# Cross attention: one loop over all head pairs, keys made in turned form, outputs split a pair later, values in two lumps

**Profiler page.** One profiled execution on the slowest core, in us unless ns is written; L12 is line 12 of the kernel. 1 busy time (PEld: TensorE's weight loads), 2 busy tenths in 40 slices (PEclk: granted clock), 3 DMA queues, 4 the chain that ended last, 5 costly groups with the idle time before them and its releaser, 6 DMA issues. The chain is left out here.

```text
span 3063.8 us, 53816 instructions
## 1 busy us (share of the span) xinstructions
PE 2815.1 (92%) x18280; PEld 1988.2 (65%) x18280; DVE 2197.7 (72%) x3383; ACT 1399.8 (46%) x2015; POOL 1597.7 (52%) x1053
## 2 busy tenths in 40 slices
PE   8999999969999999999999999999999969899996
PEld 6888888854654654554554554555455449899996
DVE  4555555558688688778778778778778774488886
ACT  3222222245544554554554554554554532366665
POOL 3222222217547547546546646645645616477885
PEclk9999999989999999999999999999999989999998
DMA  9000000020010010010010010010010024388886
GB/s 268 16 16 15 16 15 16 15 62 1 1 36 1 1 36 1 1 36 1 1 36 1 1 36 1 1 36 1 1 36 1 1 83 156 125 221 224 230 236 183
DMA packets 135358, 165.76 MB, mean 54 GB/s; under 512 B 14992, under 2 KB 105360, under 8 KB 135056
## 3 DMA queue, kind: packets, MB, share of 16 engines
q1 hardware_dynamic: 110752, 132.72, 13.5%
q0 software_dynamic: 14304, 18.75, 3.5%
q10 hardware_dynamic: 10000, 10.38, 1.4%
HBM read 115.92 MB, written 45.90 MB: 53 GB/s over the span
## 5 line engine op out<-in xcount | busy, mean ns | idle before, releaser
L813 POOL TENSOR_SCALAR raw<-raw 128x1024 f32<-128x1024 f32 x416 | 683.2, 1642 | 157.2 <-ACT raw L1058 131.8
L1058 ACT ACTIVATE raw<-b_ps 128x1024 f32<-128x1024 f32 x416 | 410.7, 1021 | 331.6 <-PE b_ps L836 323.6
L950 PE MATMUL b_ps<-raw 128*64 128x512 f32 x1664 | 427.7, 615 | 51.9 <-POOL raw L813 51.2
L1206 DVE TENSOR_TENSOR b_acc<-b_acc,raw 128x1024 f32<-128x1024 f32 x304 | 419.6, 1380 | 68.7 <-POOL raw L813 56.8
L800 POOL TENSOR_TENSOR b_knat<-raw,b_knat 128x512 fp32r<-128x512 f32 x128 | 165.2, 1291 | 426.2 <-ACT b_knat L1014 426.2
L1666 PE MATMUL c_ps<-c_xT_l,c_w_h 128*128 128x256 f32 x1504 | 307.6, 288 | 0.5 <-DVEq L1908 0.5
L950 PEld LDWEIGHTS b_ps<-raw 128*64 128x64 f32 x1664 | 95.4, 135 | 276.7 <-POOL raw L813 162.8
L836 PE MATMUL b_ps<-b_QH,b_KT_h 64*128 64x512 f32 x1024 | 235.5, 456 | 24.1 <-ACT raw L1058 24.1
L836 PEld LDWEIGHTS b_ps<-b_QH,b_KT_h 64*128 64x128 f32 x1024 | 96.9, 185 | 238.9 <-issue 185.9
L1179 DVE RECIPROCAL b_r<-b_ps 128x128 f32<-128x128 f32 x256 | 238.5, 942 | 16.7 <-PE b_ps L856 16.7
L1666 PEld LDWEIGHTS c_ps<-c_xT_l,c_w_h 128*128 128x128 f32 x1504 | 245.6, 194 | 1.8 <-DVEq L1908 0.7
(11 more groups left out here) (265 smaller groups left out, 7358.8 us busy)
## 6 DMA issues: line engine op xcount, KB each, us to landing
c_raw<-in_L_ffn_W_dram SPq DMA_DIRECT2D x117, 512.0 KB, 5.8
xs<-zeros ACTq DMA_DIRECT2D x1, 10140.0 KB, 54.6
c_xg<-xs SPq DMA_DIRECT2D x39, 260.0 KB, 6.7
b_rows<-in_ctx_dram SPq DMA_DIRECT2D x9, 1024.0 KB, 6.0
a_xt<-in_x_dram SPq DMA_DIRECT2D x72, 64.0 KB, 2.2
b_rows<-x SPq DMA_DIRECT2D x9, 512.0 KB, 5.3
x<-a_x1t SPq DMA_DIRECT2D x64, 64.0 KB, 1.9
b_x<-x SPq DMA_DIRECT2D x8, 512.0 KB, 5.0
```

The costliest lines, as they stand in the source:

```text
L813: pool.tensor_scalar(pr, pr, HI, LO, ALU.min, ALU.max).then_inc(clipped, 1)
L950: mm = pe.matmul(bank(key)[hh * HD:(hh + 1) * HD, :], V[:, t, (2 * p + hh) * HD:(2 * p + hh + 1) * HD], place(unit(p, j, a))[:, hh * B:(hh ...
L1058: ins = act.activation(place(unit(p, j, a)), both(key), ACT.Exp, scale=SCALE)
L1206: dve.tensor_tensor(total, total, pr, ALU.add).then_inc(acc_ready, 1)
```

**Timings so far.**

| what | value |
|---|---|
| median of 3 runs | 3085.69 us |
| profiled execution, its span | 3065.52 us, 3063.8 us |
| PE busy | 2815.1 us (92%) |
| DVE busy | 2197.7 us (72%) |
| POOL busy | 1597.7 us (52%) |
| ACT busy | 1399.8 us (46%) |
| mean granted TensorE clock | 0.976 |

**Reference program.**

```python
lat = layer_norm(latents, ln_lat_g, ln_lat_b)          # (8, 512, 256)
ctx = layer_norm(context, ln_ctx_g, ln_ctx_b)          # (8, 1024, 256)
q = (lat @ Wq).reshape(b, n, HEADS, DHEAD).transpose(0, 2, 1, 3)
kv = ctx @ Wkv
k, v = jnp.split(kv, 2, axis=-1)
# k and v to (b, heads, s, 64) likewise
k = apply_rope(k, cos[None, None], sin[None, None])    # [k1*cos - k2*sin, k2*cos + k1*sin]
attn = jnp.einsum('bhnd,bhsd->bhns', q, k) * 64 ** -0.5
attn = jnp.clip(attn, -11.0, 11.0)
attn = jax.nn.softmax(attn, axis=-1)
out = jnp.einsum('bhns,bhsd->bhnd', attn, v)
out = out.transpose(0, 2, 1, 3).reshape(b, n, INNER)
return out @ Wo + bo
# then x = layernorm(x + result)
```

**Modification.**

- One unrolled loop over the 64 pairs of all batches takes the place of the loop over batches with two groups. What is not attention is put between its steps: in each pair's first step (and third) a lump of products for the next pair or group.
- Keys are made per pair with the dimension on the partitions (weights as the stationary side, 512 context rows as the moving one), in two halves, so that no transposes of keys are left. Cos and sin are turned at the start. For the rotation VectorE multiplies by cos and by sin, four DMAs swap blocks of 32 partitions of the second product, and VectorE adds it. ScalarE and GpSimd split the result.
- Values of a group are made in the pairs around its beginning, by two to four tiles in a lump.
- The sum is inverted through a transpose of 32x32 blocks, a reciprocal of 16 columns and a second such transpose. The outputs of a pair are scaled one pair later and split two pairs later; a group's projection comes in the second pair of the next group.
- Normalising rows moves from VectorE to ScalarE.

```diff
+        def lump(n, j):
+
+            b, m = divmod(n, PAIRS)
+            g, p = divmod(n, PG)
+            key = [("k", n + 1, j // 2)] if n + 1 < ALL else []
+            if j == 0:
+                query = [("q", n + 1)] if n + 1 < ALL else []
+                jobs = key + ([("v", g, 4), ("v", g, 5)] if p == 0 else []) + query
+                if m == PAIRS - 2 and b + 1 < S:
+                    jobs += [("cx", b + 1, 0), ("cx", b + 1, 1), ("lx", b + 1, 0), ("lx", b + 1, 1)]
+                return jobs
+            if p == 0:
+                return [("v", g, 6), ("v", g, 7)] + key
+            if p == 1 and g:
+                return key + [("y", g - 1, 0), ("y", g - 1, 1)]
+            if p == PG - 1 and n + 1 < ALL:
+                return [("v", g + 1, 0), ("v", g + 1, 1)] + key + [("v", g + 1, 2), ("v", g + 1, 3)]
+            if m == PAIRS - 2 and b + 1 < S:
+                return key + [("cx", b + 1, 2), ("cx", b + 1, 3)]
+            return key
...
+                def swap(n, half):
+
+                    wait_drained(sp, ("k", n, half))
+                    for q in range(4):
+                        src = q + 1 - 2 * (q % 2)
+                        sp.dma_start(swap_to[32 * q:32 * q + 32, :], swap_from[32 * src:32 * src + 32, :]
+                                     ).then_inc(swapped, 16)
...
+                    terms = [u for k in range(KD) for u in three_terms(
+                        wk[0][:, k * INNER + c0:k * INNER + c0 + P], wk[1][:, k * INNER + c0:k * INNER + c0 + P],
+                        cT[0][:, k, cols], cT[1][:, k, cols])]
+                    mm = product(pe, key, terms, bank(key))
...
-                    def k_turn(g, t):
-                        pe.wait_ge(knat_ready, b * (2 * CT) + (g * CT + t + 1))
-                        for a in range(2):
-                            key = ("kt", g, t, a)
-                            wait_free(pe, key, b)
-                            for p in range(PG):
-                                at = a * PG + p
-                                mm = pe.transpose(bank(key)[:, p * P:(p + 1) * P].bitcast(F32R),
-                                                  knat[:, t % 2, at * P:(at + 1) * P], identr[:, :])
-                            fill(key, mm)
...
+                scores(pe, 0, 0)
+                for n in range(ALL):
+                    for j in range(4):
+                        if j < 3:
+                            scores(pe, n, j + 1)
+                        elif n + 1 < ALL:
+                            scores(pe, n + 1, 0)
+                        if j % 2 == 0:
+                            for key in lump(n, j):
+                                job(pe, key)
+                        values(pe, n, j)
+                        if j == 0 and n:
+                            sums(pe, n - 1)
...
+                def k_parts(n, half):
+
+                    key = ("k", n, half)
+                    cols = slice(half * HALF, (half + 1) * HALF)
+                    wait_filled(dve, key)
+                    if 2 * n + half:
+                        dve.wait_ge(k_ready, 2 * n + half)
+                    dve.tensor_tensor(turned[:, :], bank(key), cosT[:, cols], ALU.mult)
+                    drain(key, dve.tensor_tensor(swap_from[:, :], bank(key), sinT[:, cols], ALU.mult))
+
+                def k_turned(n, half):
+                    dve.wait_ge(swapped, 64 * (2 * n + half + 1))
+                    wait_drained(dve, ("k", n, half))
+                    dve.tensor_tensor(turned[:, :], turned[:, :], swap_to[:, :], ALU.add).then_inc(rotated, 1)
...
+                def sum_turned(n):
+
+                    key = ("sum", n)
+                    wait_filled(dve, key)
+                    if n:
+                        wait_drained(dve, ("o", n - 1))
+                    drain(key, dve.transpose(r[:, :], bank(key)))
+                    wait_drained(dve, key)
+                    link(dve.reciprocal(rc[:, :], r[:, :].rearrange("p (n c) -> p n c", c=32)[:, :, 0]))
+
+                def inverse(n):
+                    link(dve.transpose(r[:, :].rearrange("p (n c) -> p n c", c=32),
+                                       rc[:, :].unsqueeze(2).broadcast_to([P, B // 32, 32])))
...
+                for n in range(ALL):
+                    b, m = divmod(n, PAIRS)
+                    g, p = divmod(n, PG)
+                    more, next_b = n + 1 < ALL, b + 1 < S
+                    for j in range(4):
                         for a in range(2):
...
+                            added(n, j, a)
+                            if at == (0, 0) and n:
+                                k_turned(n, 1)
+                            if at == (0, 1):
+                                if more:
+                                    k_parts(n + 1, 0)
+                                if n >= 2:
+                                    o_lo(n - 2)
+                            if at == (1, 0) and more:
+                                q_lo(n + 1)
+                            if at == (1, 1) and more:
+                                k_turned(n + 1, 0)
+                            if at == (2, 0) and n:
+                                sum_turned(n - 1)
+                            if at == (2, 1) and n:
+                                inverse(n - 1)
+                            if at == (3, 0):
+                                if more:
+                                    k_parts(n + 1, 1)
+                                if n:
+                                    o_scaled(n - 1)
```

More of the change, by code:

```diff
@@ new lines, in cross_attention @@
+        first = [("tab", n) for n in range(4)]
+        first += [("cx", 0, 0), ("cx", 0, 1), ("lx", 0, 0), ("lx", 0, 1), ("cx", 0, 2), ("cx", 0, 3)]
+        first += [("k", 0, 0), ("k", 0, 1), ("q", 0)] + [("v", 0, t) for t in range(4)]
+        banks = {"A": 0, "B": 2, 4: 4, 5: 5, 6: 6, 7: 7}
+        order = [(key, 4 + n % 4) for n, key in enumerate(first)]
+        order += [(("s", 0, 0, a), "AB"[a]) for a in range(2)]
+        side = 0
+        for n in range(ALL):
+            for j in range(4):
+                after = (n, j + 1) if j < 3 else (n + 1, 0)
+                if after[0] < ALL:
+                    order += [(("s", *after, a), "AB"[a]) for a in range(2)]
+                if j % 2 == 0:
+                    for key in lump(n, j):
+                        order.append((key, 6 + side % 2))
+                        side += 1
+                if j == 0:
+                    order.append((("o", n), 4 + n % 2))
+                    if n:
+                        order.append((("sum", n - 1), 6 + side % 2))
+                        side += 1
@@ L685, in cross_attention @@
+        order += [(("sum", ALL - 1), 6), (("y", GROUPS - 1, 0), 7), (("y", GROUPS - 1, 1), 5)]
+        slots = Slots(order, {}, ("o",))
         filled = {s: sem(f"b_filled{s}") for s in banks}
@@ new lines, in _ @@
+                swap(0, 0)
+                swap(0, 1)
+                load_rows(1)
+                for n in range(ALL):
+                    b, m = divmod(n, PAIRS)
+                    for half in range(2):
+                        if n + 1 < ALL:
+                            swap(n + 1, half)
+                        if (m, half) == (7, 0) and b + 2 < S:
+                            load_rows(b + 2)
+                        if (m, half) == (4, 0) and b:
+                            store(b - 1)
+                        if (m, half) == (4, 1) and b:
+                            load_residual(b)
@@ L821, in scores, with root @@
-            def scores(pe, b, g, p, j):
-                n = g * PG + p
+                pool.memset(sign[:, :], 1.0).then_inc(consts, 1)
+                pool.wait_ge(consts, 3)
+                for n, q in enumerate((1, 3)):
+                    pool.memset(sign[32 * q:32 * q + 32, :], -1.0).then_inc(consts, 1)
+                    pool.wait_ge(consts, 4 + n)
+                def root(n, t0, t1):
+                    pool.wait_ge(var_ready, n + 1)
+                    pool.tensor_tensor(rs[:, t0:t1], ve[:, t0:t1], mhalf[:, 0:t1 - t0], ALU.pow).then_inc(rstd_ready, 1)
@@ new lines, in _ @@
+                root(0, 0, ROWS)
+                k_lo(0, 0)
+                k_lo(0, 1)
+                for n in range(ALL):
+                    b, m = divmod(n, PAIRS)
+                    for j in range(4):
+                        for a in range(2):
+                            u = unit(n, j, a)
+                            wait_drained(pool, ("s", n, j, a))
+                            pool.tensor_scalar(place(u), place(u), HI, LO, ALU.min, ALU.max).then_inc(clipped, 1)
+                            if (j, a) == (0, 1) and n:
+                                k_lo(n, 1)
+                            if (j, a) == (2, 0) and n + 1 < ALL:
+                                k_lo(n + 1, 0)
+                            if m == 3 and (j, a) == (0, 1) and b:
+                                root(2 * b, ROWS, ROWS + NT)
```

(225 more changed lines are left out.)

633 lines of the change are left out of this document (177 added, 456 removed).

**Forecast.** TensorE was taken to bound the cross attention; a pair falling from 28.1 to 25.4 us gave 2.7 x 64 = 173 us off, less a few us for turning tables at the start: 2915 us, range 2850 to 3010 us.

**After the run.** The kernel needs nearly the same time, 0.43% more.

The changed kernel took 3094.22 us (median of 20 runs) against 3082.41 us for the kernel before in runs beside it: a ratio of 1.0043, 95% interval 1.0028 to 1.0057. It is slower by 0.4%, where 2915 us had been forecast.

What follows compares the result with a forecast made beforehand.

Steps and rivals of the forecast that it cites:

- What TensorE must do for a pair: TensorE's work per pair in the cross attention after the change: 24.1 us, where a pair cost 28.1 us before.
- The allowance for waits: Cross attention: 1.3 us a pair added to TensorE's 24.1, 25.4 in all, so 173 us off instead of 256.
- lumps of up to five products in two banks make TensorE wait: In the cross attention, TensorE also waits for reads of the lumps' two banks; no size of its own.
- this half has the least time: Second half of keys: only one addition and a scaling between its sin product and the sum needing swapped data; unsized.
- VectorE's load: VectorE's work per pair in the cross attention: some 19.2 us, 20 to 21 with small operations, under TensorE's 24.
- The rival that was named: Key chain through the swap holds up TensorE every pair: 29 us a pair, kernel near 3145 us; chance of slower 0.10.

**Why the prediction was wrong.**

**The main cause.** The changed kernel is slower because VectorE reads the second half of the next pair's keys too late in its fixed order. TensorE makes that half in a lump of products put into the third step, in five of a batch's eight pairs before other products that share two banks with it; VectorE reads it only behind the second addition of that step, the inverse of a sum, smaller work and the first addition of the fourth step. So TensorE stands in the middle of a lump, up to 5.9 us before the turning of rows and up to 3.3 us before projections and values. VectorE waits for nothing in that time: it was busy for 94.5 of the 94.7 us that TensorE waited for its reading of keys. Moving this one reading a unit of work earlier, with a second buffer for the rotated half, took the kernel from 3094 to 2988 us, below the kernel before at 0.970 (0.967 to 0.972); the second buffer alone took 3108 us. TensorE's waits for the reading of keys fell from 95 us over the kernel (51 before other products, 42 before row transposes, 2 before sums) to 25 us, its idle time in the cross attention from 210 to 126 us. The 106 us that this gave are the larger part of the 179 us between the forecast of 2915 us and the 3094 us measured.

**What TensorE must do for a pair: right.** The forecast was 24.1 us a pair, at the distances of full clock. After the change it was busy 1630 us for 64 pairs, 25.5 us each. By the trace 145 of the 1630 us lie at the half clock; if that work took twice as long there, the same work at full clock is 1557 us, 24.3 a pair (estimate). The sizes of the pieces held (3.46 us a step, 1.5 us a half of the keys), and the key transposes went, 896 in 1600 us with 91.7 us of busy time.

**The allowance for waits: the step that failed.** The forecast gave 1.3 us a pair, 83 us in all, for everything that would not come. TensorE idled 210 us, 3.3 us a pair, against 137 us before: what the removal of the group ends won was more than lost again, in the lumps and in waits of scores for exponentials. The sentence that lumps of up to five products in two banks make TensorE wait was in the forecast, but without a size. It could have been sized from the diff: a product cannot start before the one two places before it in the two banks has been read, and between the filling and the reading of the second half of the keys VectorE's program has two additions and the inverse, 2 x 1.385 us and some 0.7 us for an operation of 512 columns in the kernel before, 3.5 us (estimate). The forecast did see that this half has the least time, but looked at the other end of it, the way from the sin product to the sum with the swapped data; what cost the time was the way from the filled bank to the sin product.

**The clock: a term that was left out.** The forecast puts nothing for the clock. The mean granted clock over the kernel fell from 0.976 to 0.961. Of 3084 us, 0.039 is 120 us of full speed not granted, against 0.024 of 3064, 74 us, before; the difference of 47 us is an upper bound for the added cost, since idle time is in it. Counted by the trace, TensorE was busy in the cross attention for 145 us at the half clock, 1.2 of 2.4 GHz, against 63 us before, which makes some 41 us more if work takes twice as long there (eight products of values took 3.68 us at 0.50 and 1.94 us at full clock). That would be most of why TensorE's busy time fell by 52 us only, where the key transposes alone had taken 105 us. So 73 us more idle time, less 52 us of busy time, gives the 21 us by which the stage is longer (1819 to 1840 us), which is the 20 us of the span. With the reading moved earlier 126 us of busy time still lay at the half clock, so little of this term came back.

**VectorE's load: right, and beside the point.** 20 to 21 us a pair were forecast, 1284 / 64 = 20.1 us were measured. It had time enough and was still late, because its free time lay where it could not be used: near 1320 us of the changed kernel, for one, it stood 6.6 us for a clipped unit (half a step's scores after GpSimd's clip) before the first addition of the third step and 0.9 us before the second, and then worked without a pause while TensorE waited, the late reading last in its order. The Trainium skill, Perfetto Trace Analysis, section Optimization Strategy, says that the same gap repeating on the engine that should be saturated can mean that there isn't enough SBUF or PSUM for the next tile. The trace shows such a gap (14 waits before row transposes from 800 to 2400 us, a short and a long one for each batch, the longest 5.9 us), but much of it was not the number of banks: with the same two banks and the reading moved, these 14 waits fell from 42 to 18 us in all. What a third bank would have done was not tried.

**The rival that was named: wrong in the part that it blamed.** The forecast's way to a slower kernel was the chain of the keys through the swap DMA. Without the swap, the sin product added as it is, the kernel took 3082 us, 12 us less; VectorE's wait for the DMA became a wait for clipped units. With the splits taking a constant, so that neither ScalarE nor GpSimd waited for a rotated key, it took 3074 us, 20 us less: the scores' waits for exponentials fell from 54 to 8 us between 800 and 2400 us, and waits for VectorE to empty the banks grew by 39 us.

**What stays open.** With both the earlier reading and constant splits the kernel took 2973 us, 58 us above the forecast. TensorE still idled 123 us of 1716 in the stage, spread over waits for several engines, none of them separated by a run. Nor was it tried what the lower clock costs by itself, or whether a third bank for the lumps, or another order of the products in them, would do as much as the earlier reading.

**What to carry to other kernels.**

When the work of a stage is pushed into lumps between the steps of a loop, draw for every shared bank who empties it and what stands before that reading in the reader's program. If long work of the reader stands before that reading, the producer waits for all of it, however much idle time the reader has elsewhere; try moving the reading ahead of that work first (here a second buffer alone gave nothing). An allowance for waits should be sized by the work that stands there, and a wait costs again behind it if the clock falls.

**What the runs showed of the hardware.**

The clock after a wait: behind a wait of 5.79 us four 128x128 transposes took 1.12 us at a granted clock of 0.50, where four before the wait had taken 0.60; from 1331 to 1334 us the clock was 0.92 again. Behind a wait of 2.38 us, in the kernel with the earlier reading, four such transposes took 0.66 us, at a granted clock of 1.00 from 1286 to 1289 us. The length of the wait alone did not decide it: behind a wait of 2.03 us, at 1454.6 us of the changed kernel, a pair of score products took 0.80 us in place of 0.51, at a granted clock of 0.50 from 1454.5 to 1457.5 us.

A DMA of 64 KB from SBUF to SBUF across partitions landed 2.0 us after its issue (median of 512), and issuing four of them kept the queue for 2.41 us.
